# A four-layer graph network: the attention weight's step moved from the first layers into layer 2, with new engine orders

### What does this kernel compute?

```python
h = relu(layernorm(x)); x = x + L0(h, adj, W)           # GraphSAGE
h = relu(layernorm(x)); x = x + L1(h, adj, W_qk, W_v)   # attention over the nodes
h = relu(layernorm(x)); x = x + L2(h, adj, W1..W3, b1..b3)  # three graph convolutions
h = relu(layernorm(x)); x = x + L3(h, adj, Wv, bv, aw, ab, Wk, bk)

def L3(X, A, Wv, bv, aw, ab, Wk, bk):
    Xw = X @ Wv + bv
    sj = Xw @ aw[:d, 0]
    si = Xw @ aw[d:, 0]
    e = leaky_relu(sj[:, None, :] + si[:, :, None] + ab[0], negative_slope=0.2)
    alpha = A * exp(e)
    transition = alpha / (sum(alpha, axis=-1) + 1e-12)
    H, Xk = 0, X
    for k in range(3):
        H = H + Xk @ Wk[k] + bk[k]
        Xk = transition @ Xk
    return relu(H)
```

### Which lines change?

`att_w` leaves its place between `turn1/0` and `qkv0/0` and stands behind `adj_k/7`, among the products of layer 2. Its bias part was eight matmuls of one column each; now one VectorE instruction multiplies and sums the four columns per partition (with the factor -2), and one matmul with a column of -0.5 adds up the partitions. VectorE's instruction stands at the head of `bias`, so `bias_made` counts one more; `bias` and `split_att` stand late in layer 2. The four lists are new; they hold the same entries, in another order, and the banks are given out anew.

```diff
 TENSOR = """
...
-    turn0/3.2 sage0/1.3 sage1/2.4 turn0/4.5 sage0/2.6 sage_y/3.7 turn1/0.0 att_w/0.1 qkv0/0.2 sage_y/4.3 qkv1/0.4
...
+    sage1/1.2 sage_y/2.3 turn0/4.4 sage_y/3.5 turn1/0.6 sage0/2.7 sage1/2.0 qkv1/0.1 qkv0/0.2 sage1/3.3 turn0/5.4
...
+    prob_col/6.0 hid2/2.1 gcn1/1.2 adj_k/7.3 att_w/0.4 hid1/4.5 gcn0/1.6 turn3/0.7 supp3/2.0 hid2/3.1 diff_y1/0.2
...
 VECTOR = """
...
-    sage_y/3 scale1/1 scale1/2 sage_y/4 turn1/1 turn0/5 stats0/7 split/3 adj_k/0 logit_row/0 degree/7 degree_inv/7
...
+    attend/5 near2/2 hid1/3 split/7 stats2/5 supp3/1 moments2/5 quotient/6 near1/4 bias/0 prob_col/6 near2/3
+    split_att/0 attend/6 hid2/2 adj_k/7 gcn1/1 gcn0/1 turn3/0 hid1/4 stats3/1 moments3/1 supp3/2 hid2/3 stats2/6
...
+        att_terms, att_share = sb("att_terms", [P, fc, 2]), sb("att_share", [P, 1])
...
             def diffusion_bias(_):
 
+                dve.wait_ge(small_landed, DMA_INC * SMALL_LOADS)
+                nc.vector.tensor_tensor_reduce(att_terms[:], att_b_cols.unsqueeze(2).to_broadcast([P, fc, 2]),
+                                               att_vec_cols, -2.0, 0.0, ALU.mult, ALU.add,
+                                               att_share[:]).then_inc(bias_made, 1)
                 dve.wait_ge(hops_landed, DMA_INC * hops)
...
@@ attention_weights
-                for c in range(fc):
-                    for s in range(2):
-                        last = nc.tensor.matmul(bank_of("att_w", 0)[:, 2 * fc:2 * fc + 1],
-                                                att_b_cols[:, c:c + 1].to_broadcast([P, P]),
-                                                att_vec_cols[:, c, s:s + 1], start=c == s == 0,
-                                                stop=c == fc - 1 and s == 1)
-                last.then_inc(mm["att_w"], 1)
+                pe.wait_ge(bias_made, 1)
+                nc.tensor.matmul(bank_of("att_w", 0)[:, 2 * fc:2 * fc + 1], att_share[:].to_broadcast([P, P]),
+                                 minus_half[:, 0:1], start=True, stop=True).then_inc(mm["att_w"], 1)
```

More of the change, by code:

```diff
@@ L32 @@
 TENSOR = """
-    turn_first/0.0 turn_first/1.1 sage_y/0.2 turn0/1.3 sage1/0.4 sage0/0.5 turn0/2.6 sage_y/1.7 sage_y/2.0 sage1/1.1
-    turn0/3.2 sage0/1.3 sage1/2.4 turn0/4.5 sage0/2.6 sage_y/3.7 turn1/0.0 att_w/0.1 qkv0/0.2 sage_y/4.3 qkv1/0.4
-    sage0/3.5 turn0/5.6 turn1/1.7 sage1/3.0 adj_k/0.1 sage1/4.2 sage0/4.3 turn1/2.4 logit_row/0.5 qkv0/1.6 qkv1/1.7
-    prob_col/0.0 sage_y/5.1 qkv0/2.2 adj_k/1.3 qkv1/2.4 turn0/6.5 logit_row/1.6 sage0/5.7 turn0/7.0 turn1/3.1
-    sage1/5.2 adj_k/2.3 sage_y/6.4 near1/0.5 qkv0/3.6 qkv1/3.7 prob_col/1.0 logit_row/2.1 sage1/6.2 turn1/4.3 hid1/0.4
@@ L38 @@
[L38 to L52, removed]
+    turn_first/0.0 turn_first/1.1 sage_y/0.2 turn0/1.3 sage_y/1.4 sage1/0.5 turn0/2.6 sage0/0.7 sage0/1.0 turn0/3.1
@@ new lines @@
+    sage1/1.2 sage_y/2.3 turn0/4.4 sage_y/3.5 turn1/0.6 sage0/2.7 sage1/2.0 qkv1/0.1 qkv0/0.2 sage1/3.3 turn0/5.4
+    sage0/3.5 adj_k/0.6 sage_y/4.7 turn1/1.0 logit_row/0.1 sage_y/5.2 turn0/6.3 qkv0/1.4 qkv1/1.5 sage1/4.6 turn1/2.7
+    sage0/4.0 adj_k/1.1 sage1/5.2 prob_col/0.3 logit_row/1.4 sage_y/6.5 turn1/3.6 prob_col/1.7 qkv0/2.0 sage0/5.1
+    qkv1/2.2 sage1/6.3 adj_k/2.4 sage0/6.5 turn0/7.6 logit_row/2.7 qkv1/3.0 near1/0.1 qkv0/3.2 sage_y/7.3 turn1/4.4
+    adj_k/3.5 prob_col/2.6 hid1/0.7 logit_row/3.0 near1/1.1 sage1/7.2 near2/0.3 sage0/7.4 turn1/5.5 qkv1/4.6 qkv0/4.7
@@ new lines @@
+    prob_col/3.0 hid1/1.1 hid2/0.2 adj_k/4.3 near2/1.4 qkv1/5.5 qkv0/5.6 turn1/6.7 logit_row/4.0 supp3/0.1 adj_k/5.2
+    near1/2.3 hid2/1.4 prob_col/4.5 logit_row/5.6 qkv0/6.7 qkv1/6.0 gcn0/0.1 gcn1/0.2 hid1/2.3 turn1/7.4 adj_k/6.5
+    near1/3.6 supp3/1.7 prob_col/5.0 logit_row/6.1 near2/2.2 hid1/3.3 near1/4.4 qkv1/7.5 qkv0/7.6 near2/3.7
+    prob_col/6.0 hid2/2.1 gcn1/1.2 adj_k/7.3 att_w/0.4 hid1/4.5 gcn0/1.6 turn3/0.7 supp3/2.0 hid2/3.1 diff_y1/0.2
+    near1/5.3 gcn0/2.4 near2/4.5 turn3/1.6 logit_row/7.7 diff_y0/0.0 supp3/3.1 gcn1/2.2 hid1/5.3 hid2/4.4 att_rows/0.5
@@ new lines @@
+    diff_y0/1.6 near1/6.7 diff_y1/1.0 near2/5.1 gcn1/3.2 hid1/6.3 turn3/2.4 supp3/4.5 gcn0/3.6 att_rows/1.7 hid2/5.0
+    near2/6.1 trans/0.2 diff_y0/2.3 diff_y1/2.4 prob_col/7.5 diff_z/0.6 gcn1/4.7 att_rows/2.0 gcn0/4.1 supp3/5.2
+    diffuse0/0.3 diffuse1/0.4 trans/1.5 hid2/6.6 near1/7.7 diff_z/1.0 gcn1/5.1 hid1/7.2 gcn0/5.3 turn3/3.4 supp3/6.5
+    diffuse1/1.6 diffuse0/1.7 diff_y0/3.0 near2/7.1 turn3/4.2 diff_y1/3.3 gcn0/6.4 gcn1/6.5 att_rows/3.6 hid2/7.7
+    diff_y1/4.0 trans/2.1 diff_y0/4.2 diff_z/2.3 att_rows/4.4 trans/3.5 supp3/7.6 diff_z/3.7 turn3/5.0 diffuse1/2.1
@@ L53 @@
+    diffuse0/2.2 diffuse0/3.3 gcn0/7.4 turn3/6.5 gcn1/7.6 diff_y1/5.7 diff_y0/5.0 trans/4.1 diffuse1/3.2 att_rows/5.3
+    diff_z/4.4 diff_y0/6.5 diff_y1/6.6 diffuse0/4.7 trans/5.0 att_rows/6.1 turn3/7.2 diffuse1/4.3 diff_z/5.4
+    diff_y1/7.5 diff_y0/7.6 diffuse0/5.7 att_rows/7.0 trans/6.1 diffuse1/5.2 diff_z/6.3 trans/7.4 diff_z/7.5
+    diffuse0/6.6 diffuse1/6.7 diffuse0/7.0 diffuse1/7.1
 """.split()
 SCALAR = """
-    turn_first/0 adj_hi/0 split_first/0 split_first/1 split/1 adj_hi/1 turn_first/1 scale0/1 sage_y/0 split/2 turn0/1
@@ L56 @@
[L56 to L70, removed]
@@ L71 @@
-    exponent/6 turn3/7 transition/6 diff_y1/6 diff_y0/6 diff_z/5 trans/6 diff_y1/7 att_rows/7 exponent/7 diff_y0/7
-    transition/7 trans/7 diff_z/6 diff_z/7
+    split_first/0 adj_hi/0 turn_first/0 turn_first/1 split_first/1 split/1 scale0/1 sage_y/0 turn0/1 adj_hi/1 scale0/2
+    split/2 sage_y/1 sage1/0 scale0/3 sage0/0 turn0/2 adj_hi/2 split/3 turn0/3 sage0/1 scale0/4 adj_hi/3 sage_y/2
+    sage1/1 sage_y/3 turn1/0 sage0/2 adj_hi/4 turn0/4 sage1/2 split/4 qkv1/0 scale0/5 sage1/3 qkv0/0 adj_hi/5 adj_hi/6
@@ new lines @@
+    turn0/5 sage0/3 split/5 scale0/6 turn1/1 sage_y/4 split/6 sage_y/5 turn0/6 qkv0/1 adj_hi/7 qkv1/1 sage1/4
+    softmax/0 turn1/2 sage1/5 softmax/1 sage0/4 turn1/3 sage_y/6 qkv0/2 sage0/5 qkv1/2 scale0/7 sage1/6 scale2/0
+    sage0/6 softmax/2 turn0/7 qkv1/3 near1/0 qkv0/3 scale2/1 sage_y/7 turn1/4 hid1/0 near1/1 near2/0 split/7 softmax/3
+    turn1/5 sage0/7 qkv1/4 qkv0/4 sage1/7 hid1/1 hid2/0 near2/1 hid2_hi/0 scale2/2 qkv1/5 qkv0/5 turn1/6 softmax/4
+    near1/2 supp3/0 hid2/1 hid2_hi/1 softmax/5 qkv0/6 qkv1/6 scale2/3 split/8 turn1/7 near1/3 hid1/2 scale2/4 supp3/1
@@ new lines @@
+    near2/2 hid1/3 near1/4 softmax/6 qkv0/7 qkv1/7 hid2/2 near2/3 hid2_hi/2 split_att/0 scale3/0 turn3/0 scale2/5
+    supp3/2 hid1/4 hid2/3 hid2_hi/3 scale3/1 near1/5 near2/4 turn3/1 diff_y1/0 diff_y0/0 supp3/3 scale2/6 hid1/5
+    softmax/7 hid2/4 diff_y0/1 att_rows/0 near1/6 hid2_hi/4 exponent/0 scale3/2 near2/5 diff_y1/1 turn3/2 transition/0
+    hid1/6 att_rows/1 exponent/1 supp3/4 hid2/5 near2/6 trans/0 hid2_hi/5 diff_y0/2 scale3/3 diff_y1/2 diff_z/0
+    att_rows/2 transition/1 scale2/7 supp3/5 exponent/2 trans/1 hid2/6 near1/7 hid2_hi/6 transition/2 turn3/3 diff_z/1
@@ new lines @@
+    scale3/4 supp3/6 hid1/7 diff_y0/3 near2/7 diff_y1/3 turn3/4 att_rows/3 exponent/3 trans/2 hid2/7 hid2_hi/7
+    transition/3 diff_y1/4 trans/3 diff_z/2 att_rows/4 supp3/7 scale3/5 diff_y0/4 exponent/4 diff_z/3 transition/4
+    scale3/6 turn3/5 trans/4 diff_y1/5 turn3/6 att_rows/5 exponent/5 diff_y0/5 diff_z/4 transition/5 scale3/7
+    att_rows/6 diff_y0/6 trans/5 exponent/6 diff_y1/6 turn3/7 diff_z/5 diff_y1/7 transition/6 att_rows/7 trans/6
+    exponent/7 transition/7 diff_y0/7 trans/7 diff_z/6 diff_z/7
@@ L73 @@
 """.split()
 VECTOR = """
[L75 to L79, removed]
@@ L80 @@
-    sage_y/3 scale1/1 scale1/2 sage_y/4 turn1/1 turn0/5 stats0/7 split/3 adj_k/0 logit_row/0 degree/7 degree_inv/7
[L81 to L98, removed]
-    moments3/7 att_col1/6 diff_z/4 att_col0/6 trans/5 diffuse0/4 alpha/6 row_inv/6 turn3/7 diff_y1/6 diff_y0/6
@@ L100 @@
-    att_col1/7 diff_z/5 diffuse1/4 att_col0/7 diff_y1/7 trans/6 alpha/7 diff_y0/7 row_inv/7 diffuse1/5 trans/7
-    diff_z/6 diffuse0/5 diffuse1/6 diff_z/7 diffuse0/6 diffuse0/7 y0/7 diffuse1/7 y1/7
+    degree/0 first_stats/0 first_stats/1 degree_inv/0 first_scale/0 first_scale/1 stats0/1 split_first/0 turn_first/0
+    split_first/1 moments0/1 degree/1 degree_inv/1 turn_first/1 degree/2 stats0/2 degree_inv/2 moments0/2 split/1
+    turn0/1 stats0/3 degree/3 moments0/3 sage_y/0 degree_inv/3 stats0/4 moments0/4 degree/4 sage_y/1 degree_inv/4
@@ new lines @@
+    stats0/5 turn0/2 stats1/0 degree/5 moments0/5 moments1/0 turn0/3 split/2 scale1/0 sage_y/2 degree/6 degree_inv/5
+    turn1/0 degree/7 sage_y/3 degree_inv/6 stats0/6 stats1/1 turn0/4 moments0/6 moments1/1 scale1/1 split/3 turn0/5
+    adj_k/0 stats1/2 stats0/7 turn1/1 logit_row/0 moments1/2 sage_y/4 scale1/2 moments0/7 stats1/3 degree_inv/7
+    turn0/6 sage_y/5 split/4 moments1/3 quotient/0 adj_k/1 turn1/2 logit_row/1 scale1/3 prob_col/0 quotient/1 attend/0
+    prob_col/1 stats1/4 stats2/0 sage_y/6 moments2/0 moments1/4 turn1/3 attend/1 adj_k/2 stats2/1 moments2/1
@@ new lines @@
```

(39 more changed lines are left out.)

### What did one profiled run look like?

How to read it: one execution, slowest core, us unless ns; L and a number is a source line. 1 busy time by engine, 2 the same in 40 slices (tenths; PEclk the granted TensorE clock), 3 DMA queues, 4 the chain that set the end, 5 groups by cost and what they waited for, 6 DMA issues and landing times.

```text
span 185.2 us, 4286 instructions; the slowest of 8 cores (182.4 to 185.2 us)
## 1 busy us (share of the span) xinstructions
PE 176.3 (95%) x1414; PEld 173.6 (94%) x1414; DVE 139.6 (75%) x472; ACT 119.8 (65%) x284; POOL 91.2 (49%) x165
## 2 busy tenths in 40 slices
PE   6679998999999999999999999999999999999993
PEld 6468998999999999999999999999999999999992
DVE  2688898669889689889979779876757674767463
ACT  3457946378874685955788596878735677565520
POOL 2275779627842626743192770202554927361222
PEclk9999997899999999999999999999999999999999
DMA  5799994000000000000000000000000100201113
GB/s 147 198 355 264 227 307 154 0 4 0 0 4 0 2 4 0 2 4 0 0 0 5 0 4 0 0 4 0 2 4 0 60 4 0 113 4 57 57 52 122
DMA packets 5205, 9.98 MB, mean 54 GB/s; under 512 B 704, under 2 KB 1856, under 8 KB 5184
## 3 DMA queue, kind: packets, MB, share of 16 engines
q1 hardware_dynamic: 4896, 9.31, 16.6%
q10 hardware_dynamic: 288, 0.39, 0.7%
HBM read 7.61 MB, written 2.10 MB: 52 GB/s over the span
## 4 chain that ended last, share of the span: by engine, by line
PE 83%; DMA 9%; SPq 6%; issue 1%; DVE 0%; DVEq 0%
PE bank L904 22%; PE bank L905 22%; PE bank L906 21%; DMA floored_s<-in_packed_dram 9%; PE bank L1048 8%; PE bank L918 4%; SPq L307 2%; PE bank L1060 2%; SPq L310 2%; PE bank L1108 1%; PE bank L1082 1%; PE bank L1097 1%; PE bank L1093 1%; PE bank L1073 0%; PE bank L1067 0%
## 5 line engine op out<-in xcount | busy, mean ns | idle before, releaser
L362 POOL TENSOR_SCALAR var_eps<-mean_var 128x2 f32<-128x2 f32 x31 | 8.0, 257 | 54.8 <-DVE mean_var L663 54.2
L904 PE MATMUL bank<-w_hop_lo,hT_hi_s 128*128 128x256 f32 (+1 forms) x96 | 28.3, 295 | 0.0
L905 PE MATMUL bank<-w_hop_hi,hT_lo_s 128*128 128x256 f32 (+1 forms) x96 | 27.0, 282 | 0.0
L906 PE MATMUL bank<-w_hop_hi,hT_hi_s 128*128 128x256 f32 (+1 forms) x96 | 27.0, 281 | 0.0
L368 POOL TENSOR_TENSOR rstd<-var_eps,minus_half 128x2 f32<-128x2 f32 x31 | 23.5, 757 | 0.7
L655 DVE BATCH_NORM_STATS2 stats<-given 128x6 f32<-128x256 f32 x62 | 22.7, 409 | 0.0
L503 ACT ACTIVATE z_s<-given,shift,rstd 128x256 f32<-128x256 f32 x32 | 17.3, 596 | 2.1 <-POOL shift L382 2.1
L904 PEld LDWEIGHTS bank<-w_hop_lo,hT_hi_s 128*128 128x128 f32 x96 | 18.1, 189 | 0.1
L905 PEld LDWEIGHTS bank<-w_hop_hi,hT_lo_s 128*128 128x128 f32 x96 | 18.2, 189 | 0.0
L906 PEld LDWEIGHTS bank<-w_hop_hi,hT_hi_s 128*128 128x128 f32 x96 | 18.1, 189 | 0.0
L475 ACT ACTIVATE hT_hi_s<-bank 128x512 fp32r<-128x512 f32 x16 | 9.5, 593 | 10.3 <-PE bank L918 7.6
(11 more groups left out here) (162 smaller groups left out, 659.4 us busy)
## 6 DMA issues: line engine op xcount, KB each, us to landing
given<-in_packed_dram SPq DMA_DIRECT2D x6, 512.0 KB, 10.7
out_dram<-given SPq DMA_DIRECT2D x7, 256.0 KB, 2.0
z_s<-in_packed_dram SPq DMA_DIRECT2D x4, 256.0 KB, 12.0
given<-in_packed_dram SPq DMA_DIRECT2D x2, 256.0 KB, 6.4
hid_s<-in_packed_dram SPq DMA_DIRECT2D x2, 256.0 KB, 16.3
floored_s<-in_packed_dram SPq DMA_DIRECT2D x2, 256.0 KB, 14.3
given<-in_packed_dram SPq DMA_DIRECT2D x3, 128.0 KB, 3.2
qkv_s<-in_packed_dram SPq DMA_DIRECT2D x1, 384.0 KB, 8.5
```

Of the source, the lines that this page charges most:

```text
L904: nc.tensor.matmul(out_ap, lh, rl, start=start, stop=False, skip_group_check=True)
L905: nc.tensor.matmul(out_ap, ll, rh, start=False, stop=False, skip_group_check=True)
L906: return nc.tensor.matmul(out_ap, lh, rh, start=False, stop=stop, skip_group_check=True)
```

### How fast was the old version?

| | |
|---|---|
| time, median of 3 runs | 186.4 us (185.78 to 188.4) |
| the profiled execution's own time | 186.97 us |
| its span on the slowest core (core 4) | 185.2 us |
| spans of the 8 cores | 182.4 to 185.2 us |
| TensorE products busy | 176.3 us (95%), 1414 instructions |
| VectorE busy | 139.6 us (75%), 472 instructions |
| ScalarE busy | 119.8 us (65%) |
| GpSimd busy | 91.2 us (49%) |
| chain that ended last | PE 83%, DMA 9%, SP's queue 6%, issue 1% |

### Faster or slower?

Run time went up by 1.3%.

The changed kernel takes 189.0 us (median, 187.73 to 189.67) against 186.4 us before: the ratio is 1.0131, with a 95% interval of 1.0095 to 1.0167. It is slower by 2.4 us (1.8 to 3.1), where 183.1 us was forecast. Times and ratios here leave out executions in the chip's slower state, in which cores show a lower granted clock: one of 209.8 us with the step moved alone, one of 207.8 us with `sage_y/1` early in the kernel before, and one of 190.0 us of the kernel before.

What follows compares the result with a forecast made beforehand. TensorE was taken to bound the kernel. 1.98 us from the chain and 1.67 us of clock loss made 3.65 us won; 186.4 - 3.65 + 0.4 gave 183.1 us, range 181.6 to 185.5.

Steps and rivals of the forecast that it cites:

- within 2%: Outcome class for the whole kernel's time, within 2% of the kernel before: chance 0.54, against 0.42 faster and 0.04 slower.
- 3.01 us: Before the first QKV product, profiled core: 0.94 us wait for the weight's load plus 2.07 us of sixteen small products.
- The step's new price: Attention step in layer 2, load in place: eight products, 0.88 us, and one of about 0.15, 1.03 us together.
- The rest of the new orders reshuffles the same products: nothing: All other re-ordering in the four lists: the same products in another order, no time won or lost.
- the 0.4 us taken for new short waits: Early in the kernel: VectorE used TensorE's pause to catch up, so 0.4 us comes back as waits, an estimate.
- foreseen as a risk: Case between forecast and slower: the clock falls again at a new wait, giving 184.8 us; no separate chance.
- The 1.67 us: Clock loss in the old step and right behind it, 1.40 + 0.27 us, taken to belong to the slower cores.
- The strongest way to slower: First 36 us: VectorE limits, pause changes name, clock falls as before, layer 2 adds 1.03 us: 187.4 us; no separate chance.

### Why was the prediction wrong?

The prediction was 183.1 us, a gain of 3.3; the kernel became 2.4 us slower (ratio 1.0131, 1.0095 to 1.0167). That this stays within 2%, to which the prediction gave the highest chance, is luck: it was expected on the other side.

**The main cause** is the new order of the first 24 us. `sage_y/1`, pair 1's first product of the GraphSAGE layer, now stands directly behind `turn0/1`, the transposes whose split into high and low parts it needs. TensorE waits 1.4 us for that split on all eight cores, and the clock is at its lower level behind the wait on six. With the old beginning of all lists put back, and the attention step still in layer 2, the ratio was 1.0050 (1.0022 to 1.0078) instead of 1.0131: the beginning is 0.81%, 1.5 of the 2.4 us. The other 0.9 us are not assigned.

**The step that failed first: "3.01 us" between the transposes and the first QKV product, counted as won.** The prediction saw a stretch in which TensorE did only the attention step and took it for time that the step costs. But the first QKV product also needs the split of the transposes just ahead of it, and ScalarE and VectorE take until about 29.0 us for that. With the step alone moved and the old orders kept, the first QKV product started on core 2 at 29.12 us instead of 29.14, after an idle 1.51 us. The sixteen products had been filling a wait. Only on two cores of the kernel before, where the step's load came late, was there something to be had: about 1.5 us on the profiled core 4 (step done at 30.64 us) and 1.0 on core 0 (30.04). This is why the gain is missing. The new order does put other products, `sage0/2` and `sage1/2`, into that wait and so wins the step's own busy time there, but pays for it elsewhere.

**The step's new price was right.** 1.03 us was forecast and 1.04 us measured in layer 2, where TensorE has no idle time to fill; its two parts were off by 0.07 and 0.08 us, one each way. With the step alone moved, the kernel was level with the one before until the step and 1.03 us behind after it. That run lost more than this price: its ratio was 1.0207, of which 0.39 us is a later product's wait for the step's bank and about 1.1 us lie outside the spans, and the rest was not followed.

**"The rest of the new orders reshuffles the same products: nothing" failed too, and this term made the kernel slower.** The new order fills the QKV product's wait, but the products that covered an earlier split, that of pair 1's first transposes, were put elsewhere. A wait of 1.4 us came there, on all eight cores, against the 0.4 us taken for new short waits. TensorE's idle time behind these transposes, up to 24 us, went from 0.51 to 1.41 us on core 2. In the kernel before, moving `sage_y/1` alone to that place made it 5.4 us slower.

**The clock was foreseen as a risk and mis-sized, at both ends.** The 1.67 us that core 4 lost behind the old step are gone, but they were counted as the loss of the slower cores in general. In the kernel before, four cores lost clock, and only core 4 lost it behind the step; cores 3, 6 and 7 lost it before 20 us, behind early waits:

```profile
core 3: 184.6 us, clock 0.988
core 4: 185.2 us, clock 0.991
core 6: 185.1 us, clock 0.991
core 7: 184.2 us, clock 0.991
```

Core 6 is only 0.1 us shorter than core 4, so in that execution the slowest core could hardly gain from core 4 alone. And the new wait has a low clock behind it on six of eight cores of the profiled execution: on three the fall begins behind the wait, on three it had begun behind an earlier one and lasted over it. With the wait filled by twelve useless transposes the clock stayed at 1.00 from 12 to 24 us on all eight cores and the ratio fell from 1.0131 to 1.0078: 1.0 us, with overlapping intervals (1.0095 to 1.0167 and 1.0040 to 1.0117). The Trainium skill, TensorE: Matmul & The Clock Gate, section What's actually happening, describes a gate with these two levels that follows TensorE's activity; this trace agrees, with 0.12 us per 256-column product at the high level and 0.22 us behind the pause.

**The parts on core 2, which lost nothing to the clock before and was the slowest after.** Its span went from 182.4 to 186.6 us. From the first transposes of pair 1 to the end it went from 169.1 to 171.4, by 2.3 us. The old step's busy time is gone: -1.53 us (its 1.70 us from 27.44 to 29.14, less 0.17 us by which the transposes ahead of it last into that). New idle time behind the transposes, up to 24 us, is +0.90, the clock there +1.72, the step in layer 2 +1.04, idle time from 24 to 60 us +0.24. This makes +2.37. So on this core the wait and the clock behind it, 2.6 us, outweigh all that the move won. The other 1.86 us lie before pair 1's first transposes (15.19 instead of 13.33 us); there the cores of both kernels spread alike (13.1 to 15.3 before, 12.9 to 15.2 after), so they can't be put down to the change from these two traces, though the order of the first layer norm may have a share: with it the kernel with the old beginning went from 1.0050 to 1.0088, with overlapping intervals.

**The strongest way to slower was near the mechanism.** It had the pause change its name and the step add 1.03 us, and gave 187.4 us. It lacked that the pause would move to a place where most cores have the low clock behind it.

### What carries over to other kernels?

Before counting an instruction's time as a gain, look up what the next instruction on that engine waits for besides it, and when that is ready; in this kernel sixteen products that stood in a wait were free, and nine in a stretch without idle time cost their full 1.04 us. When a list is re-ordered, go through each transpose whose result another engine has to split and see what still stands between it and its first user. And when the time is that of the slowest core, see whether the next slowest has the same loss at the same place. The Trainium skill, Perfetto Trace Analysis, section Optimization Strategies, says to work on the engines that TensorE waits for when it is idle; this trace agrees: sixteen products less changed nothing at a wait that the split on ScalarE and VectorE ended, 29.12 against 29.14 us.

### What did the runs show of the hardware?

On three of eight cores a pause of 1.4 us, about a microsecond behind one of 0.9 to 1.0 us, was followed within 0.9 us by the lower granted clock; on two cores the same pause was not; on the other three the clock was low by the time the pause began or 0.1 us later. More work, twelve useless transposes, kept the clock up and made the kernel 0.53% faster (estimate, overlapping intervals). A kernel in which one step was moved had 2.9 us between its slowest span and its time in three executions, against 1.8 us in its fourth and in the kernel before; nothing in the trace explains it.
